# Attention stage of a two-layer transformer kernel: new order of the drains, copies of the rotary units, and the second context block

## The edit

- Layer 0, blocks 1 to 3: ScalarE copies a unit from PSUM with its bias (`raw_out` into `unit_raw`, which frees the bank); GpSimd makes the cosine product (`cosine`), VectorE the sine product and the shuffle, GpSimd the subtraction. In the plan X0 and X1 (turned rows) stand before K0 and K1.
- The turned lows of step b+1 go to bank 4, 5 or 7 instead of bank 1, at the end of step b's TensorE work ("late lows"), with ScalarE's copy of them after that of the units. Turned output goes to bank 1, the projection to bank 2 (bank 3 for one step) instead of 7 and 6.
- The output of a step is turned one step later and projected one step later, the residual too; the two last iterations of the loop become an explicit drain. The deviation of the third block of the next norm, and so its two table loads, moves from step 14 to after the loop.
- In step 12 GpSimd makes the high part of the expert weights, in step 13 the low part; before, both were made in step 13.
- Layer 1: the context of block 1 is loaded as soon as block 0's low part is made, ahead of the loads of the summed outputs; the order of work before the first step is changed, with a square-root table load ahead of it.

```diff
+        unit_raw = sb(at, "unit_raw", [P, 2, N], F32)
...
         def ln_bank(m, n, k):
...
-                return ((4, 5), (2, 3), (4, 5), (6, 5))[n][k]
+                return ((4, 5), (6, 7), (4, 5), (6, 5))[n][k]
...
-                return ((0, 2), (6, 6))[m // 2][n] + k
+                return ((0, 2), (6, 2))[m // 2][n] + k
...
-                 3: ((2, K0), (2, X0)), 4: ((2, K1), (2, X1)), 5: ((2, Q0), (2, Q1)), 6: ((2, V0), (2, V1)),
-                 7: ((3, K0), (3, X0)), 8: ((3, K1), (3, X1)), 9: ((3, Q0), (3, Q1)), 10: ((3, V0),), 11: ((3, V1),)},
+                 3: ((2, X0), (2, K0)), 4: ((2, X1), (2, K1)), 5: ((2, Q0), (2, Q1)), 6: ((2, V0), (2, V1)),
+                 7: ((3, X0), (3, K0)), 8: ((3, X1), (3, K1)), 9: ((3, Q0), (3, Q1)), 10: ((3, V0),), 11: ((3, V1),)},
...
         def unit_no(l, m, item):
...
+        def turned_by(u, part):
...
+            return 3 * u + part + 1 if u < 4 else 12 + 2 * (u - 4) + part
...
         def slot_bank(l, m, item):
...
+        def low_bank(l, b):
...
+            return (4, 5, 7)[len(items_of(l, b - 1))] if b else 1
...
+        def wo_bank(b):
+            return 3 if b == B - 2 else 2
...
+                    sp.wait_ge(a["ctx_lo"], 1)
+                    sp.dma_start(ctx_raw[:], ctxT[:, :, N:2 * N]).then_inc(a["ctx_in"], 16)
...
-                for n in range(NBLK - 1):
+                for n in range(l, NBLK - 1):
...
-            def split_unit(f, it, par, W):
+            def unit_high(f, it, par, W):
...
+            def unit_low(f, it, par, W):
...
+            def split_unit(f, it, par, W):
+                unit_high(f, it, par, W)
+                unit_low(f, it, par, W)
...
                 def rotate(m, item):
...
-                    pool.wait_ge(a["rope"], 3 * u + 3)
+                    pool.wait_ge(a["rope"], turned_by(u, 2))
...
+                    if m:
+                        pool.wait_ge(a["cosine"], u - 3)
...
+                def cosine(m, item):
+                    u = unit_no(l, m, item)
+                    r, q = u % 2, item in (Q0, Q1)
+                    pool.wait_ge(a["raw"], u - 3)
+                    if q:
+                        pool.wait_ge(a["kk"], 2 * m + r + 1)
+                    else:
+                        pool.wait_ge(a[f"q{r}set"], 2 * m)
+                    nc.gpsimd.tensor_tensor(qk[:, r, :].rearrange("p (b s) -> p b s", b=BLK),
+                                            unit_raw[:, r, :].rearrange("p (b s) -> p b s", b=BLK),
+                                            rope_tab[:, int(q), 0].unsqueeze(1).to_broadcast([P, BLK, S]),
+                                            ALU.mult).then_inc(a["cosine"], 1)
...
-                        for m, item in items_of(l, b):
-                            if item in (K0, K1, Q0, Q1):
-                                rotate(m, item)
+                        units = [(m, item) for m, item in items_of(l, b) if item in (K0, K1, Q0, Q1)]
+                        for m, item in units:
+                            cosine(m, item)
+                        for m, item in units:
+                            rotate(m, item)
...
+                    if b == 12:
+                        pool.wait_ge(a["turn"], 12)
+                        unit_high(f, 0, 0, 768 * JT[l])
...
-                        pool.wait_ge(a["turn"], 12)
-                        split_unit(f, 0, 0, 768 * JT[l])
+                        unit_low(f, 0, 0, 768 * JT[l])
...
+                def raw_out(m, item):
+                    u = unit_no(l, m, item)
+                    r, q = u % 2, item in (Q0, Q1)
+                    act.wait_ge(a["proj"], u + 1)
+                    if u >= 6:
+                        act.wait_ge(a["rope"], turned_by(u - 2, 1))
+                        act.wait_ge(a["cosine"], u - 5)
+                    nc.scalar.activation(unit_raw[:, r, :], bank[unit_bank(l, m, item)][:], ACT.Identity,
+                                         bias=bias_col[0][:, 2 * q + r:2 * q + r + 1]).then_inc(a["raw"], 1)
...
                 def low_copy(b):
...
-                    nc.scalar.activation(low_row[:, b % 2, :], bank[1][:, 0:P], ACT.Copy).then_inc(a["lowcopy"], 1)
+                    nc.scalar.activation(low_row[:, b % 2, :], bank[low_bank(l, b)][:, 0:P], ACT.Copy).then_inc(a["lowcopy"], 1)
...
                 def output_turned_copy(b):
...
-                    nc.scalar.activation(oT[:, b % 2].rearrange("p k t -> p (k t)"), bank[7][:, 0:KT * P],
+                    nc.scalar.activation(oT[:, b % 2].rearrange("p k t -> p (k t)"), bank[1][:, 0:KT * P],
...
                 def attend():
...
-                    for b in range(B + 2):
+                    for b in range(B):
+                        if b in ((3, 5), (1, 4))[l]:
+                            normal(2 * l, 2 + b // 4)
+                        if b in (14, 15):
+                            normal(2 * l + 1, b - 14)
+                        exponential(b, 0)
+                        exponential(b, 1)
+                        if b >= 1:
+                            output_copy(b - 1)
...
-                        for m, item in items_of(l, b - 1):
-                            if l == 0 and item in (Q0, Q1):
-                                unit_out(m, item)
-                        if b in ((3, 5), (1, 4))[l]:
-                            normal(2 * l, 2 + b // 4)
-                        if b in (14, 15, B):
-                            normal(2 * l + 1, b - 14)
-                        if b < B:
-                            exponential(b, 0)
-                            exponential(b, 1)
-                        if 1 <= b <= B:
-                            output_copy(b - 1)
-                        if b < B:
-                            exponential(b, 2)
-                            exponential(b, 3)
-                        if b + 1 < B:
-                            low_copy(b + 1)
-                        if b in ((2, 6), (0, 6))[l]:
-                            context_high(2 + b // 4)
+                        if l == 0 and (b // BLK + 1, Q0) in items_of(l, b - 1):
+                            unit_out(b // BLK + 1, Q0)
+                        exponential(b, 2)
+                        exponential(b, 3)
+                        if l == 0 and (b // BLK + 1, Q1) in items_of(l, b - 1):
+                            unit_out(b // BLK + 1, Q1)
...
+                            elif item in (K0, K1, Q0, Q1):
+                                raw_out(m, item)
+                        if b + 1 < B:
+                            low_copy(b + 1)
+                        if b in ((2, 6), (0, 6))[l]:
+                            context_high(2 + b // 4)
...
-                        if b == 14:
-                            deviation(2 * l + 1, 2)
-                        if b == B:
-                            high(2 * l + 1, 0)
-                            high(2 * l + 1, 1)
+                    deviation(2 * l + 1, 2)
+                    output_copy(B - 1)
+                    output_turned_copy(B - 2)
+                    high(2 * l + 1, 0)
+                    output_turned_copy(B - 1)
+                    normal(2 * l + 1, 2)
+                    high(2 * l + 1, 1)
...
+                    root_table()
...
+                    act.wait_ge(s_vset, 3)
+                    high(2, 0)
...
-                    act.wait_ge(s_vset, 3)
-                    high(2, 0)
+                    for item in (Q0, Q1):
+                        unit_out(0, item)
...
-                    for item in (Q0, Q1):
-                        unit_out(0, item)
...
+                    if m:
+                        dve.wait_ge(a["raw"], u - 3)
+                        nc.vector.tensor_tensor(rope_b[:, r].rearrange("p (b s) -> p b s", b=BLK),
+                                                unit_raw[:, r, :].rearrange("p (b s) -> p b s", b=BLK),
+                                                rope_tab[:, int(q), 1].unsqueeze(1).to_broadcast([P, BLK, S]),
+                                                ALU.mult).then_inc(a["rope"], 1)
+                        dve.wait_ge(a["rope"], turned_by(u, 1))
+                        nc.vector.stream_shuffle(rope_b[:, r], rope_b[:, r], PAIR).then_inc(a["rope"], 1)
+                        return
+                    flat = src[:]
...
-                            in0=src[:].rearrange("p (b s) -> p b s", b=BLK),
+                            in0=flat.rearrange("p (b s) -> p b s", b=BLK),
...
-                    dve.wait_ge(a["rope"], 3 * u + 2)
+                    dve.wait_ge(a["rope"], turned_by(u, 1))
...
                 def residual(b):
...
-                    nc.vector.tensor_tensor(xres[:, b, :], bank[6][:, 0:D], xres[:, b, :], ALU.add).then_inc(a["xadd"], 1)
+                    nc.vector.tensor_tensor(xres[:, b, :], bank[wo_bank(b)][:, 0:D], xres[:, b, :],
+                                            ALU.add).then_inc(a["xadd"], 1)
...
                 def attend():
-                    for b in range(B + 2):
```

(155 more changed lines are left out.)

## The computation

```python
def attention(x, ctx):                       # x, ctx: [16, 128, 256]
    q, k, v = x @ Wq.T + bq, ctx @ Wk.T + bk, ctx @ Wv.T + bv   # split in 16 heads of 16
    q, k = rope(q), rope(k)                  # layer 0 only
    p = softmax(q @ k.T / 4 + mask)          # mask in layer 1 only
    return (p @ v).reshape(x.shape) @ Wo.T + bo

def rope(x):                                 # the even and odd columns of a head are pairs
    even, odd = x[..., 0::2], x[..., 1::2]
    return stack([even * cos - odd * sin, odd * cos + even * sin], -1).reshape(x.shape)

x = x + attention0(layernorm(x), ctx_1024)
x = x + experts0(layernorm(x))               # shared + gated sum of the chosen experts
x = x + attention1(layernorm(x), ctx_1024)
x = x + experts1(layernorm(x))
```

## Where the time went without the edit

| | value |
|---|---|
| measured, 3 runs | median 1009.05 us (1008.99 to 1009.49) |
| the profiled execution | 1007.46 us, span 1005.6 us, mean granted clock 0.951 |
| busy, share of the span | TensorE 883.6 us (88%), VectorE 653.1 (65%), ScalarE 483.2 (48%), GpSimd 376.3 (37%) |
| chain that ended last | PE 65%, DVE 11%, ACT 7%, issue 7%, POOL 5%, DMA 4% |
| steps of attention | layer 0: about 38 to 176 us; layer 1: about 546 to 678 us |

### Its profile

How to read it: one execution, slowest core, us unless ns; L and a number is a source line. 1 busy time by engine, 2 the same in 40 slices (tenths; PEclk the granted TensorE clock), 3 DMA queues, 4 the chain that set the end, 5 groups by cost and what they waited for, 6 DMA issues and landing times.

```text
span 1005.6 us, 20968 instructions
## 1 busy us (share of the span) xinstructions
PE 883.6 (88%) x7941; PEld 766.4 (76%) x7941; DVE 653.1 (65%) x1367; ACT 483.2 (48%) x800; POOL 376.3 (37%) x390
## 2 busy tenths in 40 slices
PE   4688887984799999999945899979899999999997
PEld 4566765672689999999944678757688888888886
DVE  6766674660357777777757555745976666666666
ACT  3565458530236776676624666586222222222221
POOL 4242335057205888888641223130121212121210
PEclk9699999995799999999987999999999999999998
DMA  6019110014235788888660000110000000000002
GB/s 203 22 34 271 69 69 2 1 64 153 99 116 167 212 226 237 244 214 230 171 163 29 23 3 2 33 33 1 17 28 20 28 19 22 25 19 28 16 1 84
DMA packets 46112, 85.43 MB, mean 85 GB/s; under 512 B 6240, under 2 KB 33120, under 8 KB 45920
## 3 DMA queue, kind: packets, MB, share of 16 engines
q0 software_dynamic: 14784, 46.44, 16.7%
q1 hardware_dynamic: 31264, 38.09, 12.7%
HBM read 63.73 MB, written 20.79 MB: 84 GB/s over the span
## 4 chain that ended last, share of the span: by engine, by line
PE 65%; DVE 11%; ACT 7%; issue 7%; POOL 5%; DMA 4%; SPq 0%; DVEq 0%; POOLq 0%; ACTq 0%
PE bank L1353 35%; PE bank L1389 12%; PE bank L1448 4%; DVE low_f L1182 3%; PE bank L1641 3%; PE bank L1536 2%; DMA summed<-y_sb,tile_to 2%; PE bank L1562 2%; POOL summed L456 1%; PE bank L1604 1%; PE bank L1614 1%; DMA ctx_raw<-in_ctxT 1%; DVE xres L1057 1%; PE bank L1342 1%; ACT prob L700 1%
## 5 line engine op out<-in xcount | busy, mean ns | idle before, releaser
L1067 DVE TENSOR_TENSOR hid<-bank,act_sb 128x512 f32<-128x512 f32 x88 | 60.8, 691 | 142.7 <-ACT act_sb L639 129.7
L639 ACT ACTIVATE act_sb<-bank 128x512 f32<-128x512 f32 x88 | 52.6, 598 | 199.9 <-PE bank L1353 165.7
L1353 PE MATMUL bank<-xT_hi,w_hi 128*128 128x512 f32 x352 | 141.5, 402 | 8.1 <-issue 5.3
L1353 PE MATMUL bank<-xT_lo,w_hi 128*128 128x512 f32 x352 | 140.8, 400 | 8.4 <-issue 8.3
L1353 PE MATMUL bank<-xT_hi,w_lo 128*128 128x512 f32 x352 | 140.5, 399 | 5.5 <-issue 5.5
L1057 DVE SCALAR_TENSOR_TENSOR xres<-bank,gate,xres 128x256 f32<-128x256 f32 x320 | 132.7, 475 | 1.0 <-PE bank L1389 1.0
L394 POOL TENSOR_TENSOR w_hi<-w_raw,zero_col 128x768 fp32r<-128x768 f32 (+1 forms) x20 | 31.9, 1595 | 249.5 <-PE bank L1389 241.4
L456 POOL DMA_INDIRECT summed<-y_sb,tile_to x46 | 98.5, 2141 | 26.6 <-issue 12.7
L1353 PE MATMUL bank<-xsT_hi,w_hi 128*128 128x256 f32 x368 | 105.9, 288 | 2.3 <-DVE xsT_lo L1024 1.5
L1389 PE MATMUL bank<-w_hi,hid_hi 128*128 128x256 f32 x352 | 101.6, 289 | 6.6 <-DVE hid_lo L1072 5.8
L1353 PE MATMUL bank<-xsT_hi,w_lo 128*128 128x256 f32 x368 | 102.7, 279 | 0.0
(11 more groups left out here) (204 smaller groups left out, 2186.4 us busy)
## 6 DMA issues: line engine op xcount, KB each, us to landing
w_raw<-in_fw SPq DMA_DIRECT2D x18, 384.0 KB, 3.0
sorted_x<-empty_row SPq DMA_DIRECT2D x2, 2967.0 KB, 20.7
xs<-sorted_x SPq DMA_DIRECT2D x23, 258.0 KB
ctx_raw<-in_ctxT SPq DMA_DIRECT2D x8, 512.0 KB, 4.2
summed<-empty_row SPq DMA_DIRECT2D x1, 2304.0 KB, 26.7
xres<-in_x SPq DMA_DIRECT2D x4, 512.0 KB, 6.5
xn_all<-summed SPq DMA_DIRECT2D x4, 512.0 KB, 5.6
out_x<-xres SPq DMA_DIRECT2D x4, 512.0 KB, 3.0
```

Of the source, the lines that this page charges most:

```text
L639: nc.scalar.activation(act_sb[:, r, :], bank[2 * r + 1][:], ACT.Silu).then_inc(f["act"], 1)
L1067: nc.vector.tensor_tensor(hid[:, r, :], bank[2 * r][:], act_sb[:, r, :], ALU.mult).then_inc(f["hid"], 1)
L1353: last = nc.tensor.matmul(dst, lh, rh, start=(i == 0), stop=(i == len(pairs) - 1))
```

## On the chip

The kernel now needs 1.7% less time.

The changed kernel takes 991.71 us (median of 4 runs, 990.07 to 993.55) against 1009.02 us for the kernel before: 17 us less, ratio 0.9832, 95% interval 0.9806 to 0.9857. Its profiled execution has a span of 988.4 us.

What follows compares the result with a forecast made beforehand. The prediction took layer 1's steps as bound by TensorE, layer 0's as not, with TensorE waiting for chains through VectorE, ScalarE and GpSimd. Terms of 8, 8 and 4 us sum to 20: 1009 - 20 = 989 us, range 979 to 999.

Steps and rivals of the forecast that it cites:

- the second context loaded early: Start of layer 1: with the context out of the way, the normalized rows' path and first step move up; 8 us.
- the shorter steps of layer 0: Layer 0's attention steps: relieving VectorE and freeing banks by one copy recovers a third of 22.9 us idle, 8 us.
- the ends of attention: Both layers: two 1.28 us table loads leave the steps, and GpSimd's weight split stops delaying one step's lows; together 4 us.
- takes a PSUM product of 0.74 us off VectorE: Layer 0's steps: each of 12 units spares VectorE one such product, 9 us in all.
- the products of the first rows move up by 5 to 9 us: Start of layer 1: rows' normalization no longer waits behind the context's copy on ScalarE, so their products start 5 to 9 us earlier.
- The prediction's way to a slower kernel, 1021 us: All 32 steps: the lows' copy becomes each chain's tail, 1 us per step, 32 us eaten; chance of slower 0.04.

## Review

### Why the prediction was right in the sum and wrong in its terms

The prediction was 989 us, range 979 to 999; measured 991.7 us. Its sum was 20 us: 8 for the second context loaded early, 8 for the shorter steps of layer 0, 4 for the ends of attention. The profile shows 4.3, 0.6 and 11.4 us; 1.5 us came from layer 1's steps, for which the sum had no term. All three terms were off, by factors of 2 to 13, and that the errors made up for each other was luck.

**The main cause: the end of attention, 11.4 of 17 us; mis-sized at 4.** The prediction counted two table loads of 1.28 us in each layer and a GpSimd split that no longer holds a step up. It counted durations. But the third block's deviation (a square root on ScalarE for the next norm) stood between two steps of a chain: ScalarE loaded the root's table, made the root, normalized the second block, loaded the exponentials' table, and only then made the last step's exponentials, for which TensorE waited. When the deviation alone was put back into the changed kernel, the time rose from 991.7 to 1005.5 us, and the two ends took 13.6 us more. The loads themselves are 5.1 us of that. Another 4.5 us is TensorE's own work at a lower clock: with the deviation in its old place the granted clock was 0.96 over layer 0's end and 0.93 over layer 1's, without it 1.00 in both, and the same matmuls were busy 30.2 instead of 28.5 us and 42.1 instead of 39.2 us. The remaining 4 us were not taken apart. GpSimd's split, which the prediction had in the same term, was worth at most 0.8 us: TensorE waited 1.0 us behind it in step 14 of layer 0, and 0.2 us with the split in two steps. The Trainium skill, in ScalarE: Activation LUTs, What ACT_TABLE_LOAD costs, gives 1283 ns for a load, which the trace agrees with, and 2.66 us for a switch with its drain; here root or exponentials followed the load at once, and 1.3 us were all.

**It is the order on ScalarE, not the one move.** With the deviation moved alone in the kernel before, the ratio was 0.9988 (0.9971 to 1.0005): four table loads fewer were made and step 14 was 2.0 us shorter, but the load, the root and 2.1 us of normalization then stood in front of the last output's copy, and the clock over layer 0's end stayed at 0.96. With the normalization behind the last copies and GpSimd's split in two steps as well, but TensorE's order and banks as before, the ratio was 0.9911 (0.9887 to 0.9935), and the ends took 10.9 us less, at a granted clock of 1.00. So the later projections and the other banks, the most visible part of the change, are not what made the ends shorter.

**The step that failed: "takes a PSUM product of 0.74 us off VectorE", 8 us expected in layer 0's steps, 0.6 measured.** VectorE was not relieved. Of its two products from PSUM for a rotary unit, 0.74 us each, one went away, and the other, now with both operands in SBUF, took 1.54 us on average and up to 1.77 us, because GpSimd's cosine product and subtraction ran beside it. That the product left behind would keep its price was assumed without a reason. The row maxima, which VectorE takes behind the units, came later, and TensorE waited 11.1 us for them; its granted clock was 0.89 over 54 to 70 us and over 125 to 140 us, where the kernel before had 1.00. The 0.6 us are even the best of three profiles: two more kernels with the same code up to step 12 reached it 2.1 and 3.8 us later, so that the steps rather cost something. Three runs show the mechanism. With the units made as before and all else changed, step 12 began 4.1 us earlier, and the whole took 990.4 us (ratio 0.9837, against 0.9832), no more than with the copies and GpSimd's products. With both products on VectorE from SBUF, a product took 0.66 to 0.71 us alone and 1.75 us under GpSimd's subtraction (993.9 us in all, ratio 0.9868). With the sine product read from PSUM and everything else kept, it took 0.75 us, step 12 began 6.4 us earlier, and the kernel took 987.5 us, ratio 0.9785 (0.9758 to 0.9812), against 0.9832 (0.9806 to 0.9857) for the changed kernel. The Trainium skill states this rule in SBUF — State Buffer, SBUF: two separate sides: a VectorE operation with two SBUF inputs and a GpSimd operation that reads SBUF hold the shared ports exclusively, and whichever comes second waits for the whole of the first. The traces agree: where VectorE's product came second it ended 0.5 us after GpSimd's operation, where its first sum of layer 1 came second it ended 1.1 us after it, and where that sum came first it took its usual 1.23 us and GpSimd's operation 3.27 instead of 2.33 us.

**The early context: predicted 8, measured 4.3 us.** The reasoning was right that the context was what the products of the first rows waited behind: with the load late again, the way from the load of the summed outputs to step 1 grew from 41.7 to 49.4 us, and the whole took 1002.3 us. (In its profile another 5.0 us of the difference had come up in layer 0 already, whose work is the same; why is open.) The forecast that the products of the first rows move up by 5 to 9 us came true as well: from the load of the summed outputs to the first of them it was 21.8 us and is 15.7 us, 6.1 us less. But 1.8 us of these were lost again up to step 1. And the low part of the context, made early by GpSimd, now fell on VectorE's first sum, which took 3.25 instead of 1.23 us. The new order of the other work at this place costs something by itself, too: with a late load it was 2.2 to 3.5 us slower than the old order (49.4 against 45.9 to 47.2 us). Which piece of that order costs it was not tried, nor what the way would be without the collision.

**The prediction's way to a slower kernel, 1021 us, did not come.** The late lows (the lows of the next step, turned at the end of a step's TensorE work) were to make every step 1 us longer at worst. Layer 1's steps 1 to 12, which have them and no rotary units, became 1.5 us shorter together, and with the units made as before step 12 of layer 0 began 4.7 us earlier than in the kernel before.

Open is why time won in layer 0's attention is partly lost in the stage of experts behind it: of 4.1 us won with the units as before, 2.0 were left at its end, of 6.4 us with the sine product from PSUM, 4.2. No kernel changes that stage, and from the first activation of the experts to the load of the summed outputs it took 328.7 to 334.4 us in the nine profiles, so a difference of 2 us between two of them shows little.

### What to carry to other kernels

Before work is moved from VectorE to GpSimd, look at where the operands of both lie: here a VectorE product that read PSUM took 0.75 us beside GpSimd, and with both operands in SBUF up to 1.77 us, so that a copy out of PSUM, meant as a relief, doubled the product's time. A rare small operation with a function of its own on ScalarE costs little by its duration and much by its place: put it, and the long work that hangs on it, behind the last copies that TensorE waits for, and price it by the chain, stall and clock included. And price the parts of a change one by one in the run: here a sum within 3 us of the measured gain hid one term of 8 that gave nothing and one of 4 that gave 11. A milestone read from one profile of a kernel is good to a few us only: equal code reached the same step up to 3.8 us apart.

### What the runs showed of the hardware

- A 128x512 float32 product of VectorE: 0.66 to 0.71 us from SBUF alone, 0.75 us from PSUM beside a GpSimd product, 1.75 to 1.77 us from SBUF when it began 0.05 to 0.4 us behind a GpSimd operation of 1.27 to 1.62 us. The wait goes both ways: GpSimd's subtraction took 1.49 us on average in the changed kernel and 1.28 us where VectorE read PSUM.
- A 128x1024 sum of VectorE took 3.25 us when it began 0.2 us after a GpSimd operation of 2.33 us, and 1.21 to 1.23 us alone. When it began 0.2 us before, it took 1.23 us and the GpSimd operation 3.27 us.
- A stall of TensorE at the end of attention lowered its granted clock over the stretch from 1.00 to 0.96 in layer 0 and to 0.93 in layer 1, and made the same matmuls 1.7 and 2.8 us longer in sum.
